# Narrow causal attention: a stack of 48 rows per head, scores computed once for the maximum and once turned

## The edit

Per head, a stack of 48 rows holds high, low and high parts of 16 dimensions, so that one matmul per head gives all three passes. High and low parts are stored to a DRAM tensor and loaded back as stacks, those of even heads at row 0 and of odd heads at row 64. `max_scores` computes scores with queries on rows, only for VectorE's maximum. The negated maxima are transposed and put by DMA into a 49th row of the query stacks, against a row of ones in the key stacks. `turned_scores` computes, 13 steps later, the scores with keys on rows and the maximum already subtracted; ScalarE's exponential of them is at once the operand of the value products. A column of ones beside the 16 columns of the values gives the sums; after the products the result is copied, transposed back, divided by the sums, and transposed again for the out-projection. GpSimd's division and the probability transposes and their copies are gone from the narrow units. Work behind the attention moves 15 steps later (`SH`). The DMAs of the stacks and the maxima are issued by SyncE in its own order, among the weight loads.

```diff
-AHEAD = 4
+AHEAD = 8
 START = 1
 
 UN = 12
 UW = 12
 N_P, N_PT = 4, 3
+N_E = 6
+T_LAG = 13
+SH = T_LAG + 2
+KQ, KT = 3 * HD, 3 * HD + 1
 
...
-        qr = sb("qr", [P, 2, 2, C, S], F32R)
-        kr = sb("kr", [P, 2, C, S], F32R)
-        kbd = sb("kbd", [P, 2, C, 8, S], F32R)
+        qr = sb("qr", [P, 2, C, 2, S], F32R)
+        kr = sb("kr", [P, C, 2, S], F32R)
+        stk = sb("stk", [P, 2, 2, 8, S], F32R)
         vn = sb("vn", [P, 2, 2, NH, 32])
         an = sb("an", [P, 2, C, S])
-        prob = sb("prob", [P, N_P, 512])
-        probT = sb("probT", [P, N_PT, 512])
...
+        qkd = nc.dram_tensor("qk_stacks", (2 * B, 2, D, 3, S), F32, kind="Internal").ap()
...
+        def slot(b):
+
+            return (b + 1) % 2
+
+        def stack(which, e, rows, b, pr, cols):
+
+            return stk[64 * e:64 * e + rows, slot(b), 0 if which == "q" else 1, pr, cols]
+
+        S_KINDS = [(half, e, kind) for half in range(2) for e in range(2) for kind in ("first", 0, 1)]
+        T_KINDS = [(half, e, kind) for half in range(2) for e in (1, 0) for kind in (0, 1, "quad")]
+
...
-        WIDE_AT = 67
-        WIDE_FROM = 83
-        WIDE_READY = 89
-        STEPS_END = {0: WIDE_FROM + 34 if stop > 3 else WIDE_READY, 4: (B - 1) * UN + 23}
+        WIDE_AT = 67 + SH
+        WIDE_FROM = 83 + SH
+        WIDE_READY = 89 + SH
+        STEPS_END = {0: WIDE_FROM + 34 if stop > 3 else WIDE_READY, 4: (B - 1) * UN + 23 + SH}
         FRONT_STEPS = 24
...
+            def max_scores(sub, n, b, k):
+
+                half, e, kind = S_KINDS[k]
+                if k % 6 == 0:
+                    pe.wait_ge(stacked[slot(b)][half], 64 * (slot_uses(sub, b) + 1))
+                pe.wait_ge(n_max.sem, n_max.free(n, 2))
+                v = by_head(pS[n % 2][:, :], kind)
+                if kind == "first":
+                    pe.matmul(v, identb[:, :], tri[:, :, :], start=True, stop=False, skip_group_check=True)
+                    q0, nk, heads = 0, P, range(4)
                 else:
-                    tl, g = h0 // 8, h0 % 8
-                    for pq, pk in PASSES:
-                        a = pe.matmul(v, qr[:, b % 2, pq, tl, q0:q0 + P], kbd[:, pk, tl, g:g + nh, 0:nk],
-                                      start=False, stop=(pq, pk) == PASSES[-1], skip_group_check=True)
-                a.then_inc(score.sem, 1)
+                    pe.matmul(v[:, :, P:S], identb[:, :], tri[:, 0:2, :], start=True, stop=False, skip_group_check=True)
+                    q0, nk, heads = P, S, (2 * kind, 2 * kind + 1)
+                for i, c in enumerate(heads):
+                    a = pe.matmul(v[:, i, :], stack("q", e, KQ, b, 4 * half + c, slice(q0, q0 + P)),
+                                  stack("k", e, KQ, b, 4 * half + c, slice(0, nk)),
+                                  start=False, stop=True, skip_group_check=True)
+                a.then_inc(n_score.sem, 1)
+
+            def turned_scores(sub, n, b, k):
+
+                half, e, kind = T_KINDS[k]
+                if k % 6 == 0:
+                    pe.wait_ge(m_land[slot(b)][half], 32 * (slot_uses(sub, b) + 1))
+                pe.wait_ge(n_exp.sem, n_exp.free(n, 2))
+                v = by_head((pT, pO[1])[n % 2][:, :], "first" if kind == "quad" else "second")
+                if kind == "quad":
+                    pe.matmul(v, identb[:, :], triT[:, :, :], start=True, stop=False, skip_group_check=True)
+                    k0, q0, heads = P, P, range(4)
+                else:
+                    pe.matmul(v[:, :, 0:P], identb[:, :], triT[:, 0:2, :], start=True, stop=False, skip_group_check=True)
+                    k0, q0, heads = 0, 0, (2 * kind, 2 * kind + 1)
+                for i, c in enumerate(heads):
+                    a = pe.matmul(v[:, i, :], stack("k", e, KT, b, 4 * half + c, slice(k0, k0 + P)),
+                                  stack("q", e, KT, b, 4 * half + c, slice(q0, S)),
+                                  start=False, stop=True, skip_group_check=True)
+                a.then_inc(n_turn.sem, 1)
+
+            def weighted_values(sub, b, half, second):
+
+                quad = quad_at(sub, b, half) + second
+                e = 1 - second
+                if second == 0:
+                    if half == 0:
+                        result(pe, "v", sub, b)
+                    pe.wait_ge(n_out.sem, n_out.free(half_at(sub, b, half), 1))
+                pe.wait_ge(n_exp.sem, n_exp.done(3 * quad + 2))
+                first = 3 * quad
+                for kt in range(2):
+                    for c in range(4):
+                        h = 8 * half + 2 * c + e
+                        src = (pexp[:, (first + c // 2) % N_E, (c % 2) * S:(c % 2 + 1) * S] if kt == 0
+                               else pexp[:, (first + 2) % N_E, c * P:(c + 1) * P])
+                        a = pe.matmul(pO[0][32 * c:32 * c + 32, e * S + kt * P:(e + 1) * S], vn[:, b % 2, kt, h, :], src,
+                                      start=second == 0 and kt == 0, stop=kt == 1, skip_group_check=True)
+                a.then_inc(n_pv.sem, 1)
+
+            def turn_max(sub, b, half):
+
+                pe.wait_ge(n_max.sem, n_max.done(N_AT[sub] + b * UN + 6 * half + 5))
+                bank, n = take("mT", sub, b, half)
+                pe.transpose(bank[0:NH, 0:P], nmx[:, half, :, :, :].rearrange("p e c t -> p (e c t)"),
+                             ident[:, :]).then_inc(gfull[n], 1)
+
+            def turn_out(sub, b, half):
+
+                pe.wait_ge(n_out.sem, n_out.done(half_at(sub, b, half)))
+                bank, n = take("oT", sub, b, half)
+                for w in range(4):
+                    a = pe.transpose(bank[:, w * P:(w + 1) * P], ou[:, w * P:(w + 1) * P], ident[:, :])
+                a.then_inc(gfull[n], 1)
 
...
-            def value_unit(sub, u0, o, o0, u, first, b, h0, kind):
+            def wide_value(u0, o, o0, u, first, b, h0, kind):
                 if first:
                     pe.wait_ge(oread.sem, oread.free(o0 + o, 2))
                 pe.wait_ge(copied.sem, copied.done(u0 + u))
@@ -469,15 +585,8 @@
                 for q in range(4):
                     h, kt = (h0 + q, 0) if kind == "first" else (h0 + q // 2, q % 2)
                     src = probT[:, u % N_PT, q * P:(q + 1) * P]
-                    if sub == 3:
-                        a = pe.matmul(bank[:, h * P:(h + 1) * P], vw[:, 2 * b + kt, :], src, start=kt == 0,
-                                      stop=kind == "first" or kt == 1, skip_group_check=True)
-                    else:
-
-                        r, q0 = (h % 8) // 2, 0 if kind == "first" else P
-                        a = pe.matmul(bank[32 * r:32 * r + 32, q0:q0 + P], vn[:, b % 2, kt, h, :], src,
-                                      start=kind == "first" and h % 2 == 0,
-                                      stop=h % 2 == 1 and (kind == "first" or kt == 1), skip_group_check=True)
+                    a = pe.matmul(bank[:, h * P:(h + 1) * P], vw[:, 2 * b + kt, :], src, start=kt == 0,
+                                  stop=kind == "first" or kt == 1, skip_group_check=True)
                 a.then_inc(pved.sem, 1)
...
-                    if o == -8:
+                    if o == 5:
                         project_values(sub, b)
-                    if o == 17:
+                    for half in range(2):
+                        if o == 6 * half + 7:
+                            turn_max(sub, b, half)
+                        if o == T_LAG + 6 * half + 9:
+                            turn_out(sub, b, half)
+                    if o == SH + 15:
+                        for half in range(2):
+                            result(pe, "oT", sub, b, half)
+                        pe.wait_ge(n_inv, 2 * half_at(sub, b, 1) + 2)
+                        transpose_batch(aq, "aT", sub, b)
+                    if o == SH + 17:
                         out_projection(sub, b, wout if sub == 0 else xo)
                     if sub == 0 and stop > 1:
-                        gated_softmax(b, o)
+                        gated_softmax(b, o - SH)
                     if sub == 0 and stop > 2:
-                        feed_forward(b, o)
+                        feed_forward(b, o - SH)
                     if o == LAST_AT[sub] and stop > (3 if sub == 0 else 5):
                         pe.wait_ge(x_done[2 if sub == 0 else 4], b + 1)
                         transpose_batch(X[:, 2 * b:2 * b + 2, :], "last", sub, b)
...
                 for s in range(start, STEPS_END[sub]):
                     at = unit(sub, s)
                     if at is not None:
-                        b, k, _ = at
-                        if k == 0:
-                            pe.wait_ge(qk_low, 2 * (BATCHES_AT[sub] + b) + 2)
-                            result(pe, "v", sub, b)
-                        if k % 3 == 0:
-                            pe.wait_ge(k_spread[k // 3], 4 * 16 * (BATCHES_AT[sub] + b + 1))
                         if sub == 0 and s == 0:
```

(226 more changed lines are left out.)

165 lines of the change are left out of this document (90 added, 75 removed).

## The computation

```python
def _L0_attn_ref(x, Wqkv, bqkv, Wout, bout):          # 16 heads of 16 columns; also _L1_xattn_ref
    qkv = jnp.einsum('bsh,oh->bso', x, Wqkv) + bqkv
...
    scores = jnp.einsum('bhqd,bhkd->bhqk', q, k) * scale
    scores = jnp.where(causal, -jnp.inf, scores)
    attn = jax.nn.softmax(scores, axis=-1)
    out = jnp.einsum('bhqk,bhkd->bhqd', attn, v)
    out = out.transpose(0, 2, 1, 3).reshape(B, S, H)
    return jnp.einsum('bsh,oh->bso', out, Wout) + bout
```

## Where the time went without the edit

| what | value |
|---|---|
| time, median of 3 runs | 813.53 us (813.41 to 815.86) |
| the profiled execution: its time, as the span of its core | 816.1 us |
| TensorE matmuls | 739.0 us busy (91%) |
| TensorE weight loads | 601.9 us (74%), overlapping the matmuls |
| VectorE, ScalarE, GpSimd | 510.7 (63%), 335.7 (41%), 296.9 us (36%) |
| scores of the narrow units (L453) | 288 matmuls of 512 columns, from 16.6 to 640.2 us |
| DMA | 25.16 MB, mean 31 GB/s |

### Its profile

The page is one execution under the profiler, slowest core; times in us unless marked ns, Lnnn a source line. Parts: engine busy times, 40 slices in busy tenths (PEclk is TensorE's granted clock), DMA queues, the critical chain, the costliest instruction groups (busy, mean ns, idle before and its releaser), DMA issues. The chain is left out here.

```text
span 816.1 us, 14174 instructions
## 1 busy us (share of the span) xinstructions
PE 739.0 (91%) x4648; PEld 601.9 (74%) x4648; DVE 510.7 (63%) x1170; ACT 335.7 (41%) x1095; POOL 296.9 (36%) x320
## 2 busy tenths in 40 slices
PE   6999989897578899998998998799999999999993
PEld 4777766665357798887887887577777778888882
DVE  2556697776665644563563564475666567777777
ACT  2675537643424442460460441454554432222220
POOL 5544443232100531350350352545654314343331
PEclk9999999996869999999999999899999989999998
DMA  4740000000100001010010000100001001111101
GB/s 126 216 125 19 14 14 8 1 1 2 32 1 1 27 11 33 27 43 1 26 48 0 1 2 0 35 19 20 9 20 47 1 1 43 53 39 58 39 19 52
DMA packets 20230, 25.16 MB, mean 31 GB/s; under 512 B 4432, under 2 KB 16208, under 8 KB 20176
## 3 DMA queue, kind: packets, MB, share of 16 engines
q1 hardware_dynamic: 20176, 24.48, 10.7%
HBM read 19.23 MB, written 1.05 MB: 25 GB/s over the span
## 5 line engine op out<-in xcount | busy, mean ns | idle before, releaser
L933 POOL TENSOR_TENSOR prob<-prob,rinv 128x512 f32<-128x512 f32 x144 | 149.9, 1042 | 265.0 <-DVE rinv L1331 264.8
L1082 ACT ACTIVATE prob<-pS,nmax 128x256 f32<-128x256 f32 (+1 forms) x384 | 157.5, 420 | 214.7 <-DVE nmax L1325 214.3
L1325 DVE TENSOR_REDUCE nmax<-pS 128x4 f32<-128x512 f32 x144 | 99.0, 688 | 98.0 <-PE pS L453 74.5
L1336 DVE COPY probT<-pT 128x512 f32<-128x512 f32 x144 | 96.6, 671 | 18.0 <-PE pT L461 17.4
L453 PE MATMUL pS<-kbd,qr 128*128 128x512 f32 x288 | 97.2, 447 | 0.0
L461 PE MATMUL pT<-ident,prob 128*128 128x128 f32 x576 | 87.5, 275 | 8.5 <-DVE probT L1336 7.8
L461 PEld LDWEIGHTS pT<-ident,prob 128*128 128x128 f32 x576 | 69.7, 141 | 30.6 <-issue 17.0
L478 PE MATMUL pO<-probT,vn 128*32 128x128 f32 x768 | 88.1, 277 | 0.0
L1082 ACT ACTIVATION_READ_ACCUMULATOR prob<-pS,nmax 128x1 f32 x384 | 77.8, 203 | 0.0
L478 PEld LDWEIGHTS pO<-probT,vn 128*32 128x32 f32 x768 | 62.5, 109 | 16.4 <-issue 15.9
L1184 ACT ACTIVATE sg<-pS 128x512 f32<-128x512 f32 x34 | 20.3, 597 | 104.4 <-PE pT L613 52.3
(11 more groups left out here) (173 smaller groups left out, 1300.4 us busy)
## 6 DMA issues: line engine op xcount, KB each, us to landing
wqkv<-in_wexp SPq DMA_DIRECT2D x17, 384.0 KB, 3.1
kbd<-kr SPq DMA_DIRECT2D x128, 32.0 KB, 2.0
ww<-in_wwide SPq DMA_DIRECT2D x8, 512.0 KB, 3.7
qw<-in_wgT SPq DMA_DIRECT2D x1, 1024.0 KB, 7.4
qw<-in_wuT SPq DMA_DIRECT2D x1, 1024.0 KB, 9.5
ww<-in_wwide SPq DMA_DIRECT2D x8, 128.0 KB, 3.4
wqkv<-in_wqkvT SPq DMA_DIRECT2D x3, 256.0 KB, 3.7
X<-in_x SPq DMA_DIRECT2D x1, 768.0 KB, 9.0
```

The source lines that it names most:

```text
L933: pool.tensor_tensor(v, v, rinv[:, u % N_P, 0:n].unsqueeze(2).broadcast_to(list(v.shape)), ALU.mult).then_inc(normed.sem, 1)
L1082: e = act.activation(dst[:, h, :], src[:, h, :], ACT.Exp, bias=nmax[:, u % N_P, h:h + 1], accum_out=rsum[:, u % N_P, h:h + 1])
L1325: dve.reduce_max(nmax[:, u % N_P, 0:v.shape[1]], v, AX.X, negate=True).then_inc(maxed.sem, 1)
L1336: dve.tensor_copy(probT[:, u % N_PT, :], pT[:, :]).then_inc(copied.sem, 1)
```

## Measured

New time over old: 1.1132, so slower.

The changed kernel takes 911.67 us (median of 4, 900.42 to 917.14), against 814.69 us before in the same series: a ratio of 1.1132, 95% interval 1.1088 to 1.1176; the ratio leaves out the slowest run, which lies more than 1.5% above the fastest. By the medians it is slower by about 97 us. The profiled execution took 900.42 us, its core's span is 898.6 us.

A forecast was written before the change was run, and what follows sets the result against it. The prediction took TensorE to bound both narrow attentions: 42 to 61 us off over 96 units, counted as 51, less 30 for the DRAM round trip and lag, gains about 21 us. Predicted 793 us, range 768 to 825.

The forecast's parts named there:

- counting TensorE time at the cost of full-row products and at full clock: Narrow attentions: TensorE bounds both, so its time is counted, 0.78 us for three 512-column passes, 0.26 us a pass.
- the scores 0.06 to 0.16 us cheaper a unit: Narrow units: 1,024 score columns instead of 1,536 take 0.26 us off; a second mask puts 0.1 to 0.2 on.
- The rival it named: Narrow scores: 128-column products at 0.4 us, not 0.1 to 0.2; 256 add some 60 us, near 830; slower 0.28 overall.
- The gain in TensorE time: Both narrow attentions: net 0.44 to 0.64 us less a unit, over 96 units 42 to 61 us.
- The value products: Narrow units: they keep their columns, spread over four column groups, 0 to 0.1 us off a unit.
- 51 faster before the charges: Narrow attentions: a gain of 51 us in TensorE time, before 30 us are charged against it.
- its bound in the second attention: Second narrow attention: TensorE is busy 27.70 and 27.60 us in two 28 us stretches; taken to bound both narrow attentions.
- The charge of 30 us for the round trip and the lag: Narrow attentions: the DRAM round trip and scores 13 steps behind cost 20 us in the first, 10 in the second, estimated.

The follow-up runs named there:

- run 13: Not a follow-up run: words of "the turned scores run 13 steps behind", where run is a verb; no measured time belongs to it.

## Looking back

### Why the prediction was wrong

**The cause.** The change cuts the narrow score products from 128 contracted rows to 48 or 49. Beside those, TensorE's clock did not stay up and their weight loads were not hidden. The clock was granted at 0.67 and 0.69 of full speed over the two narrow attentions (0.99 before), at 0.50 for long stretches in which the engine was busy 96% of the time. With the same products taken over all 128 rows, and nothing else changed but a one-time zeroing, the kernel took 823.68 us instead of 911.67: that is 88 of the 97 us lost. Extra long products of 48 rows left the clock at 0.57 and brought 1063.84 us; extra masks of 128 rows brought it to 0.86, and 897.91 us with the extra work included. So in these runs the clock went with the rows of the products, and not with a lack of columns or of work. Some products of 48 rows among others did not bring it down: the kernel before, with only its score passes cut to 48 rows beside full-row transposes and value products, ran at 1.00 once the clock was up.

The Trainium skill's page "TensorE: Matmul & The Clock Gate" (section "What's actually happening") says that the clock is set by how busy TensorE has been. The trace agrees on the two levels, but here the clock stood at 0.50 while the profile had the engine busy for 36.59 of 38 us.

**The second part of it.** Even at full clock the 48-row products cost more than their columns: a mask with two 256-column products takes 0.65 us, with 128 rows 0.36. In the kernel before, with its passes cut to 48 rows, a unit took 0.33 us longer at full clock, by estimate 32 us of the 33.8 us that this run lost (849.68 us); in its second narrow attention the clock also came up 13 us after the first score instead of 3, and its mean there was 0.94. The 88 us are therefore clock and unhidden weight loads together. Their shares were not measured apart, but two estimates bound the clock's. The 0.29 us between 0.65 and 0.36, over the 192 units of the changed kernel, make 56 us if all of it lies on the path, which leaves at least 32 of the 88 us to the clock. And tripled masks brought back most of the clock and 13.8 us, with up to 54 us of added work in them (0.21 us a unit for two more masks of 256 columns, twice that for 512), so what they gave back of the clock is worth between about 14 and 68 us.

**The step that failed: counting TensorE time at the cost of full-row products and at full clock.** The prediction took pass, mask and product costs from rows with 128 contracted rows and a clock of 1.00, shared them out by columns, and gave neither the 48 rows nor the clock a term. It forecast the scores 0.06 to 0.16 us cheaper a unit: one pass of three off, 0.1 to 0.2 us on for a second mask. Measured at the higher clock a unit with two products is 0.65 us, at the lower 1.05, and a step has two such units, 1.30 or 2.10 us; the mask and three passes that they replace took 0.82 us in the kernel before.

**The rival it named was not the one that came.** It feared that a 128-column product would cost 0.4 us instead of 0.1 to 0.2. Four of them took 0.59 us at full clock and 1.05 at half, so 0.15 and 0.26 each. That is 0.15 with 48 rows or 128: at full rows four took 0.58 us, and that kernel was within 1% of before.

**The gain in TensorE time came out near the forecast in part by luck, and most of it was not on the path.** Forecast were 42 to 61 us less of TensorE. With 128 rows its busy time is 675.4 us against 739.0, 63.6 less. But two terms missed in opposite directions. The value products were to save 0 to 0.1 us a unit; by successive starts they took 0.57 us in a third of the units and 0.99 in the rest, and take 0.79 us for three units now, by estimate 0.59 us a unit or 56 us in all. The scores were to save 0.06 to 0.16 us a unit; even with 128 rows a step's two units of 0.36 us, or of 0.62 with four heads, replace 0.81 or 0.92 us, which saves nothing on average. And that kernel is 8 us slower than before, not 51 faster before the charges. The zeroing, which put its first score 7.8 us later, explains only a part; two reasons more are seen.
- The stretch from the first feed-forward product to the wide attention is not bounded by TensorE: its work there fell from 85.9 to 68.6 us, the stretch only from 106.5 to 104.0. The prediction read its bound in the second attention alone and applied it to both.
- The feed-forward begins 15 steps later. Steps got shorter, but 51 of them took 114.5 us where 36 took 111.7. That eats what the first attention saved.

**The charge of 30 us for the round trip and the lag.** The prediction charged 20 us in the first attention and 10 in the second, because keys and queries go out to DRAM and back and the turned scores run 13 steps behind. The first score came 8.6 us later than before. With 128 rows TensorE waited 38.5 us for these stacks of keys and queries, against 9.8 us for spread keys before. With the stacks read from data already there, 11 us came back (812.45 us), all of it in the second attention; so the charge of 10 us there was about right. In the first attention the first score then came 10.2 us earlier, but the turned scores waited 12.0 us for the DMA of their maxima, which SyncE issued 10.6 us after TensorE had turned them, behind weight loads and the store of the next batch. There the charge cannot be put down to the round trip alone: the order of the DMA issues has a part in it.

### What to carry to other kernels

Before splitting a full-row product into per-head products of few rows, count rows as well as columns: here partial rows lost the hiding of weight loads and the clock together, 88 us of 912. After such a change read the granted clock beside the busy share; a bound engine that is busy and slow looks the same in the busy row as one that is busy and fast. And a saving on the bounding engine counts only in stretches where it bounds: read the busy share of each stretch, and count the steps that a longer lag puts ahead of the next stage.

### What the runs showed of the hardware

- The granted clock went with the rows of the products: with long 48-row products added TensorE was busy 254.36 of 259.40 us at a mean of 0.57; with 128-row masks added instead it was 0.86. In the kernel before with 48-row passes, beside full-row transposes and value products, it stayed at 1.00 once it was up, about 13 us after the first score of the second narrow attention instead of 3.
- A full-row mask ahead of 48-row products takes 0.20 us by successive starts, ahead of 128-row products 0.04. The Trainium skill's page "TensorE: Matmul & The Clock Gate" (section "Step-by-step: what each phase is for") says that a weight load is pulled ahead of running products when the row groups don't conflict or the background buffer takes it. The trace shows hidden loads between full-row products and unhidden ones around 48-row products, at the same clock: with 128 rows the score weights were loaded from the start of the mask (both at 603.15 us), with 48 rows 0.21 us after it (655.79 and 656.00 us).
- Value products with 32 columns of weights were faster by turns over column groups (the 32 output rows that a product's weights fill): 16 instructions (eight of 256 and eight of 128 columns, over four groups) took 0.79 us by successive starts (663.91 and 664.70 us) in the changed kernel, where eight of 128 columns took 0.57 us over two groups (591.83 and 592.40 us) and 0.99 us on one (594.81 and 595.80 us) in the kernel before.
